# Attention values and softmax sums as concurrent 32-column strips of TensorE, with the in-loop projections in the same shape

**Trace summary.** The page is one execution under the profiler, slowest core; times in us unless marked ns, Lnnn a source line. Parts: engine busy times, 40 slices in busy tenths (PEclk is TensorE's granted clock), DMA queues, the critical chain, the costliest instruction groups (busy, mean ns, idle before and its releaser), DMA issues.

```text
span 1412.8 us, 22402 instructions; the slowest of 8 cores (1406.5 to 1412.8 us)
## 1 busy us (share of the span) xinstructions
PE 1318.8 (93%) x7272; PEld 597.4 (42%) x7272; DVE 603.5 (43%) x1339; ACT 743.3 (53%) x802; POOL 43.8 (3%) x66
## 2 busy tenths in 40 slices
PE   3899999999999999899999999999999998987997
PEld 1444444444444444544444444444444444332333
DVE  5736455464311112544353443443533534333545
ACT  1322221221111110067888888787888887888772
POOL 1000000010000002000000000000000000000000
PEclk9999999999999999999999999999999999999999
DMA  9433242424334442000000100000000000007885
GB/s 252 109 51 83 53 99 36 99 42 64 49 83 93 80 92 52 16 16 1 16 1 1 31 1 1 16 1 16 1 1 16 1 1 16 1 8 181 228 206 155
DMA packets 31245, 80.22 MB, mean 57 GB/s; under 512 B 3744, under 2 KB 3872, under 8 KB 31008
## 3 DMA queue, kind: packets, MB, share of 16 engines
q1 hardware_dynamic: 23184, 50.37, 12.6%
q0 software_dynamic: 7520, 28.31, 12.4%
q10 hardware_dynamic: 432, 0.10, 0.0%
HBM read 90.31 MB, written 16.78 MB: 76 GB/s over the span
## 4 chain that ended last, share of the span: by engine, by line
PE 82%; ACT 7%; issue 5%; DVE 4%; DMA 2%; DVEq 0%; ACTq 0%; POOL 0%; SPq 0%; POOLq 0%
PE sc L454 16%; PE av L559 14%; PE sc L538 10%; PE pf L496 10%; PE sc L478 8%; PE pf L504 8%; PE av L454 8%; ACT ex L639 5%; PE pf L525 4%; PE av L478 4%; DVE avs L805 1%; DMA wgu<-wgu 1%; ACT rs L626 1%; DMA xo<-x_own 1%; ACT xn L589 1%
## 5 line engine op out<-in xcount | busy, mean ns | idle before, releaser
L639 ACT ACTIVATE ex<-sc,bias 128x1024 bf16<-128x1024 f32 x544 | 578.8, 1113 | 198.7 <-PE sc L538 196.8
L559 PE MATMUL av<-ex,vv 128*128 128x512 bf16 (+3 forms) x1280 | 285.5, 349 | 17.6 <-DVE avs L805 9.8
L454 PE MATMUL sc<-xn,wgu 128*128 128x512 bf16 x1024 | 230.5, 383 | 7.2 <-ACT xn L589 4.0
L538 PE MATMUL sc<-qq,kk 64*128 64x512 bf16 (+3 forms) x1280 | 193.1, 351 | 25.5 <-ACT ex L639 23.6
L496 PE MATMUL pf<-xn,wqk_s 128*128 128x512 bf16 x768 | 195.0, 381 | 7.4 <-DVE vv L752 5.5
L559 PEld LDWEIGHTS av<-ex,vv 128*128 128x128 bf16 x1280 | 117.2, 98 | 139.8 <-issue 43.1
L454 PEld LDWEIGHTS sc<-xn,wgu 128*128 128x128 bf16 x1024 | 100.2, 99 | 127.9 <-issue 12.4
L504 PE MATMUL pf<-wv,xn 128*128 128x256 bf16 x1024 | 131.9, 273 | 3.7 <-DVE vv L752 3.6
L538 PEld LDWEIGHTS sc<-qq,kk 64*128 64x128 bf16 x1280 | 56.2, 93 | 174.1 <-issue 167.6
L606 ACT ACTIVATE tg<-sc 128x512 f32<-128x512 f32 x64 | 38.3, 598 | 164.4 <-PE sc L454 164.4
L454 PE MATMUL av<-xn,wgu 128*128 128x512 bf16 x512 | 117.4, 383 | 1.2 <-ACT xn L589 1.2
(11 more groups left out here) (63 smaller groups left out, 739.2 us busy)
## 6 DMA issues: line engine op xcount, KB each, us to landing
wgu<-wgu POOLq DMA_DIRECT2D x24, 512.0 KB, 6.5
xo<-x_own SPq DMA_DIRECT2D x16, 512.0 KB, 16.1
xr<-x_oth SPq DMA_DIRECT2D x16, 512.0 KB, 6.6
g_spill<-ag SPq DMA_DIRECT2D x32, 256.0 KB, 3.2
gs<-g_spill SPq DMA_DIRECT2D x32, 256.0 KB, 6.9
xs<-x_t SPq DMA_DIRECT2D x32, 256.0 KB, 7.1
out_t<-os SPq DMA_DIRECT2D x32, 256.0 KB, 5.2
wd<-wd POOLq DMA_DIRECT2D x8, 768.0 KB, 9.0
```

Source lines behind the costliest of these rows:

```text
L454: mm = tensor.matmul(dst, wgu[hc % 4][:, first + ec * 128:first + (ec + 1) * 128], xn_group(q)[:, ec, :], start=(ec == 0), stop=(ec == EC ...
L538: mm = tensor.matmul(sc[k % 2][:, hd * 512 + c0:hd * 512 + c0 + w], kk[p % 2][hd * 64:(hd + 1) * 64, slot * 128:(slot + 1) * 128], qq[p % ...
L559: mm = tensor.matmul(av[hd][:, q0:q0 + w], vv[p % 4][:, slot, hd * 64:hd * 64 + 128], ex[k % 4][:, hd * 512 + c0:hd * 512 + c0 + w], start ...
L639: scalar.activation(ex[k % 4][:], sc[k % 2][:], AF.Exp, scale=SM, bias=bias[:, NJ * p + j:NJ * p + j + 1]).then_inc(exp_done, 1)
```

**Old kernel.**

| | before |
|---|---|
| median of 3 executions | 1414.93 us (1414.31 to 1417.35) |
| span of the profiled execution, slowest core (core 7) | 1412.8 us |
| cores, from fastest to slowest | 1406.5 to 1412.8 us |
| mean granted clock, share of full | 0.992 to 0.996 |
| TensorE busy | 1318.8 us (93%), 7272 matmuls |
| ScalarE busy | 743.3 us (53%) |
| VectorE busy | 603.5 us (43%) |
| exponentials (L639) | 544, 1113 ns each, 578.8 us busy |
| value matmuls (L559) | 1280, 285.5 us busy |
| score matmuls (L538) | 1280, 193.1 us busy |
| key and query projections (L496) | 768, 195.0 us busy |
| value projections (L504) | 1024, 131.9 us busy |

**Task.**

```python
def reference(x, Wq, Wk, Wv, Wo, w_gate, w_up, w_down):
    xn = _layernorm(x, axis=-1)
    q = split_heads(xn @ Wq) + pos[None, None]        # 16 heads of 64
    k = split_heads(xn @ Wk) + pos[None, None]
    v = split_heads(xn @ Wv)
    scores = jnp.einsum('bhqd,bhkd->bhqk', q, k) * 1024 ** (-0.5)
    scores = jnp.where(causal_mask[None, None], m_inf, scores)
    out = jnp.einsum('bhqk,bhkd->bhqd', jax.nn.softmax(scores, axis=-1), v)
    s = out.transpose(0, 2, 1, 3).reshape(B, S, E) @ Wo
    gate = jnp.einsum('bsd,hd->bsh', xn, w_gate / 127)
    up = jnp.einsum('bsd,hd->bsh', xn, w_up / 127)
    g = _silu(jnp.einsum('bsh,dh->bsd', jax.nn.silu(gate) * up, w_down / 127))
    return x + s * g
```

**Patch.** The channels of values, and the rows of the output projection with them, are put in another order on the host: 32 channels of head 0, 32 of head 1, 32 of head 0, 32 of head 1. The values of a step are then four matmuls with 32 stationary columns each, which write the four 32-partition strips of one bank; strips 0 and 2 read head 0's exponentials, strips 1 and 3 head 1's. The ones columns in the values are gone, and with them the tiles' 192-element layout and the memsets of GpSimd. The softmax sums are matmuls of their own, with 32 columns of ones: both heads of an even step in strips 0 and 1 and those of the odd step beside it in strips 2 and 3 of a second bank. They come one batch after the values; VectorE adds the even and odd halves, and ScalarE does a logarithm of 64 partitions and two exponentials of 64. The exponentials have eight buffers, where they had four. Each projection matmul in the loop is four matmuls of 32 stationary columns; those before and after the loop stay at 128. Output projections in the last pair begin one or two batches later.

```diff
+    lanes = np.arange(E).reshape(NP, 2, 2, 32).transpose(0, 2, 1, 3).reshape(-1)
...
-        wv=np.ascontiguousarray(columns(Wv, 256)).reshape(NP // 2, 128, 2 * E),
-        wo=np.ascontiguousarray(Wo),
+        wv=np.ascontiguousarray(columns(Wv[:, lanes], 256)).reshape(NP // 2, 128, 2 * E),
+        wo=np.ascontiguousarray(Wo[lanes]),
...
+def opens(k):
+    return is_first(k) or (STEP[k][2] == 1)
+
+
+def closes(k):
+    return is_last(k) or is_last(k + 1)
...
-for _q, _at in ((0, 7), (1, 15), (2, 24)):
+for _q, _at in ((0, 8), (1, 16), (2, 26)):
...
-    ex = [at(f"ex{i}", H + 57344 + 2048 * i, [1024]) for i in range(4)]
-    vv = [halves(at(f"vv{i}", a, [NT * 192]), NT)
-          for i, a in enumerate((H + 65536, H + 77824, WR, H + 94208))]
+    ex = [at(f"ex{i}", H + 57344 + 2048 * i, [1024]) for i in range(8)]
+    vv = [halves(at(f"vv{i}", a, [NT * 256]), NT) for i, a in enumerate((H + 73728, TA))]
+    un = [at(f"un{i}", WR + 8192 + 2048 * i, [512], F32) for i in range(2)]
...
-    avs = [at(f"avs{i}", XR + 8192 + 2048 * i, [512], F32) for i in range(2)]
+    den = [at(f"den{i}", XR + 8192 + 2048 * i, [512], F32) for i in range(2)]
...
-        av = [e(nc.psum_tensor(f"av{i}", [128, 512], F32)) for i in range(2)]
+        av = e(nc.psum_tensor("av", [128, 512], F32))
+        sm = e(nc.psum_tensor("sm", [128, 512], F32))
...
-                for i in range(4):
-                    if i == 3:
-                        for par in range(2):
-                            gpsimd.wait_ge(g_spilled[par], 16 * 2 * EC)
-                    gpsimd.memset(vv[i][:, :, 64:128], 1.0).then_inc(ones_set, 1)
...
-                def fill(unit, half):
+                def fill(unit, half, strips):
                     n = UNIT[unit]
                     dst = pf[n % 2]
+                    lanes = [slice(32 * t, 32 * t + 32) for t in range(4)] if strips else [slice(0, 128)]
...
-                            mm = tensor.matmul(dst[:], wqk[:, first + ec * 128:first + (ec + 1) * 128],
-                                               xn_group(g)[:, ec, :], start=(ec == 0), stop=(ec == EC - 1))
+                            for lane in lanes:
+                                at0 = first + ec * 128
+                                mm = tensor.matmul(dst[lane, :], wqk[:, at0 + lane.start:at0 + lane.stop],
+                                                   xn_group(g)[:, ec, :], start=(ec == 0), stop=(ec == EC - 1))
                         if half == 1:
                             mm.then_inc(fill_full, 1)
...
-                            mm = tensor.matmul(dst[:, 0:256], xn_tile(c)[:, ec, :],
-                                               wv[duo % 2][:, ec * 256:(ec + 1) * 256],
-                                               start=(ec == 0), stop=(ec == EC - 1))
+                            for lane in lanes:
+                                mm = tensor.matmul(dst[lane, 0:256], xn_tile(c)[:, ec, lane],
+                                                   wv[duo % 2][:, ec * 256:(ec + 1) * 256],
+                                                   start=(ec == 0), stop=(ec == EC - 1))
...
-                            tensor.wait_ge(ones_set, min(4, 2 * (p // 2) + 2))
                         if block_of(k) >= 1:
-                            tensor.wait_ge(av_read, 2 * block_of(k))
+                            tensor.wait_ge(av_read, block_of(k))
                     tensor.wait_ge(exp_done, k + 1)
                     if masks_of(k):
                         tensor.wait_ge(masked, MASKED_BY[k])
                     for piece in pieces:
                         slot, q0, w, c0, _ = piece
-                        for hd in range(2):
-                            mm = tensor.matmul(av[hd][:, q0:q0 + w],
-                                               vv[p % 4][:, slot, hd * 64:hd * 64 + 128],
-                                               ex[k % 4][:, hd * 512 + c0:hd * 512 + c0 + w],
+                        for t in range(4):
+                            mm = tensor.matmul(av[32 * t:32 * t + 32, q0:q0 + w],
+                                               vv[p // 2 % 2][:, slot, p % 2 * 128 + 32 * t:p % 2 * 128 + 32 * t + 32],
+                                               ex[k % 8][:, t % 2 * 512 + c0:t % 2 * 512 + c0 + w],
                                                start=is_first(k), stop=is_last(k) and piece is pieces[-1])
                     mm.then_inc(av_done, 1)
 
+                def sums(ks):
+
+                    n = max(len(STEP[k][3]) for k in ks)
+                    for k in ks:
+                        if opens(k) and block_of(k) >= 1:
+                            tensor.wait_ge(sm_read, block_of(k))
+                    for idx in range(-n, 0):
+                        for k in ks:
+                            pieces = STEP[k][3]
+                            if idx < -len(pieces):
+                                continue
+                            _, q0, w, c0, _ = pieces[idx]
+                            for hd in range(2):
+                                t = 2 * (k % 2) + hd
+                                mm = tensor.matmul(sm[32 * t:32 * t + 32, q0:q0 + w], ones[:, 0:32],
+                                                   ex[k % 8][:, hd * 512 + c0:hd * 512 + c0 + w],
+                                                   start=opens(k), stop=closes(k) and idx == -1)
+                            if idx == -1:
+                                mm.then_inc(sm_done, 1)
+
                 for piece in FIRST:
                     for unit, half in piece:
-                        fill(unit, half)
+                        fill(unit, half, False)
                 for b in range(NBATCH):
                     scores(2 * b)
                     scores(2 * b + 1)
                     early = b >= 1 and is_last(2 * b - 2)
                     if early:
                         values(2 * b - 2)
+                    apart = b >= 2 and is_last(2 * b - 4)
+                    if apart:
+                        sums([2 * b - 4])
                     for unit, half in FILL[b]:
-                        fill(unit, half)
+                        fill(unit, half, STRIPS)
                     if b >= 1:
                         if not early:
                             values(2 * b - 2)
                         values(2 * b - 1)
+                    if b >= 2:
+                        sums([2 * b - 3] if apart else [2 * b - 4, 2 * b - 3])
                 values(NSTEP - 2)
                 values(NSTEP - 1)
+                sums([NSTEP - 4, NSTEP - 3])
+                sums([NSTEP - 2, NSTEP - 1])
...
-                def log_sum(blk, hd):
-                    if hd == 0:
-                        scalar.wait_ge(av_read, 2 * (blk + 1))
-                        if blk >= 1:
-                            scalar.wait_ge(ao_done, blk)
-                        scalar.activation(rs[0:64, :], avs[0][64:128, :], AF.Ln).then_inc(ln_done, 1)
-                    else:
-                        scalar.activation(rs[64:128, :], avs[1][0:64, :], AF.Ln).then_inc(ln_done, 1)
-
-                def reciprocal(blk):
-                    scalar.wait_ge(ln_done, 2 * (blk + 1))
-                    scalar.activation(rs[:], rs[:], AF.Exp, scale=-1.0).then_inc(rs_done, 1)
+                def log_sum(blk):
+                    scalar.wait_ge(sm_read, blk + 1)
+                    scalar.activation(den[blk % 2][0:64, :], den[blk % 2][0:64, :], AF.Ln).then_inc(ln_done, 1)
+
+                def reciprocal(blk, half):
+                    scalar.wait_ge(ln_done, blk + 1)
+                    if half == 0 and blk >= 1:
+                        scalar.wait_ge(ao_done, blk)
+                    scalar.activation(rs[64 * half:64 * half + 64, :], den[blk % 2][0:64, :], AF.Exp,
+                                      scale=-1.0).then_inc(rs_done, 1)
...
-                    if k >= 4:
-                        scalar.wait_ge(av_done, k - 3)
-                    scalar.activation(ex[k % 4][:], sc[k % 2][:], AF.Exp, scale=SM,
+                    if k >= 8:
+                        scalar.wait_ge(sm_done, k - 7)
+                    scalar.activation(ex[k % 8][:], sc[k % 2][:], AF.Exp, scale=SM,
                                       bias=bias[:, NJ * p + j:NJ * p + j + 1]).then_inc(exp_done, 1)
-                    for ago in (5, 6, 7):
-                        for last in (k - ago, k - ago + 1):
-                            if last >= 0 and last - last % 2 == k - ago and is_last(last):
-                                if ago == 5:
-                                    log_sum(block_of(last), 0)
-                                elif ago == 6:
-                                    log_sum(block_of(last), 1)
-                                else:
-                                    reciprocal(block_of(last))
-                log_sum(NP * NJ - 1, 0)
-                log_sum(NP * NJ - 1, 1)
-                reciprocal(NP * NJ - 1)
```

(105 more changed lines are left out.)

**Predicted.** TensorE's matmul order was taken to set the pace in seven of eight pairs. Saving 0.217 us in 238 batches (52 us), plus a few us of waits, less under 1 us for sums: net about 50, 1365 us, range 1328 to 1432.

**After the run.** About level: a run takes 0.34% more time than it did.

The changed kernel takes 1421.2 us (median of 18 executions), the one before 1415.11 us (18 executions); the ratio is 1.0034, with a 95% interval of 1.0025 to 1.0043. It is 0.3% slower. The forecast was 1365 us, faster.

The account below looks back on a forecast made before the run.

Parts of the forecast that it names:

- Three passes for four, if four strips stream together: Value and sum matmuls of two steps in the attention loop: three TensorE passes replace four, saving 0.217 us a batch, 52 us.
- ScalarE then goes to about 89% of the loop, so it seldom blocks it: Attention loop after the saving: ScalarE is busy about 89% and seldom holds TensorE up, so the 52 us show.
- One copy of a bank in place of two takes a few us of waits off: Block readout in the loop: one bank copy for two, with eight exponential buffers, saves a few us of waits.
- The term for the one bank: Block readout in the loop: the few us of waits saved by copying one bank in place of two.
- If a strip can't be fed faster than every 50 ns: In-loop v projections: each takes 1.6 us, 0.64 more, 61 us over 96; kernel 1430 us; slower given 0.22.
- the rival: Slow feeding of strips with their weight loads: 96 in-loop v projections cost 61 us more, 1430 us; slower given 0.22.
- The shape changes: Switches of TensorE's array shape in each loop batch: they stay at two, to and from the scores, so no added cost.

**Why the prediction was wrong.**

The main cause: TensorE became faster by what was forecast, but no longer set the pace of the loop. It stood 55.6 us for ScalarE's exponentials where it had stood 23.6, and 22.4 us for VectorE to empty the one bank of the sums. The forecast was a saving of one pass of 217 ns in each of the 238 batches of the first seven pairs, 52 us. With the normalisation left out and the exponentials halved, so that ScalarE seldom held TensorE up, regular batches took 2.17 us with the change and 2.38 without: the 0.21 is there. With the complete kernels the first seven pairs went from 668.1 to 670.1 us and the last from 102.4 to 106.6. Four steps of the argument are to be judged.

**"Three passes for four, if four strips stream together": right.** Four strips of 512 columns take 0.215 us. The Trainium skill (TensorE: Matmul & The Clock Gate, Part 3) gives 2.38 times for three column tiles of 512 columns, and this trace, in steady state, shows four tiles in the time of one.

**"ScalarE then goes to about 89% of the loop, so it seldom blocks it": the step that failed.** It compared busy shares and took the slower engine's as the pace. But two score buffers tie both engines into one chain over two batches: an exponential ends, 0.15 us later the odd step's scores start, TensorE does that batch's projection, values and sums until the next even scores (1.95 us with the change, 2.15 before), 0.55 us later ScalarE starts, and two exponentials take 2.12 us. That is 4.76 us for two batches, 2.38 each, where TensorE needs 2.17 and ScalarE 2.12. Before it was 4.97, or 2.49 each, for TensorE's 2.38. Only one of two batches' savings lies in the chain, so each regular batch gained 0.11 us and not 0.21. ScalarE went to 80% of the middle of the loop, not to 89. Over the loop, both times without normalisation: with exponentials halved the change gains 36.4 us, with whole exponentials 14.5. Most of these 22 us are the coupling; about 3 are the last pair's, and about 3 are gaps in the first three pairs in which TensorE had run out of instructions, which the kernel with halved exponentials lacks.

**"One copy of a bank in place of two takes a few us of waits off": wrong in sign.** VectorE now reads the block out in three operations of 0.69 us and not two, from one sums bank, and in a fixed order. At the short first block of a pair TensorE stood for it twice: batch 2 took 3.86 us for 2.39, since the masks lay behind the sums' readout, and batch 4 5.17 for 2.38, since the sums lay behind the scaling, which waited for ScalarE's reciprocal. Batch 3, in which the kernel before stood for its own readout, gave 2.28 us back (3.03 for 5.31), so the three batches together became 2.0 us longer, 14 us in seven pairs. Moving the readout ahead of the scaling shortened the loop by 17.8 us and made the kernel 1403.6 us, 0.9% faster than before the change. (That the masks hold batch 2 is read from the trace; no run moved them.) The normalisation as a whole turns a lead of 14.5 us in the loop into a lag of 6.0, 20.5 us, and the 17.8 are mostly the same loss: with the readout first batch 4 takes 3.14 us, and it took 3.56 with no normalisation and the old order. Without any normalisation batches 0 to 5 stay 2.2 us a pair behind the forecast, about 16 us. The Trainium skill (TensorEngine Tiling (Array Packing), PSUM Bottleneck) says that tiling speeds up TensorE but not the reading of PSUM. This case agrees: TensorE stood 2.53 us in one such batch, and the last of what it stood for was two reads of 0.69 us.

So from a full saving of 0.217 us in 272 batches, 59 us (238 were counted, 52): about 22 us less by the waits at the starts of pairs and in the last pair (36.4 are left), 22 less by the coupling and what comes with it, and 20.5 less by the normalisation. That gives the loop's loss of 6 us, which is the kernel's. The term for the one bank was forecast as a few us of gain.

**"If a strip can't be fed faster than every 50 ns": the rival was wrong as put, but had a point.** A strip of 256 columns every 27 ns was sustained. (Its price was put a little low: eight whole matmuls took 0.88 us and not 0.98, which holds a change of shape, so 50 ns a strip would be 0.72 us more a projection and not 0.64.) But in the last pair TensorE at times ran out of instructions, on the slowest core for up to 3.8 us. With the output projections as whole matmuls again that pair took 101 us where it had taken 101.6 to 113.2: 5 us on the median core, more on the slowest, which sets the metric. It is a smaller cause and lies within the sum above, not beside it. With all projections whole the kernel took 1428.1 us, so making the projections strips was a gain on balance and not why the change lost.

The shape changes stayed at two a batch, as forecast. A third one, in that same run with whole projections, made pairs 0 to 6 13 us longer. The Trainium skill (TensorEngine Tiling (Array Packing), Key Properties) says that a change of tiling mode drains TensorE. The trace agrees in so far as a third change costs 0.11 us where TensorE waits for nobody; 0.06 us a batch is left of it on average.

Still open: with ScalarE's block-end work placed behind odd steps the middle of each pair gained 1.6 us and its last batches lost as much (the kernel stayed at 1403.4 us). Two thirds of that loss are TensorE running out of instructions; why it does there is not settled. A second bank for the sums, and masks ahead of the readout at the start of a pair, were not tried.

**What to carry to other kernels.**

When two engines hand double buffers to each other, write down the chain through both (end of the one, latency, the other's work until the hand-over, latency) before crediting a saving: here the engine that was 95% busy gave only half of what it saved in a regular batch, and neither engine was full afterwards. When work moves to a single accumulator bank, look at what stands ahead of its readout in the reading engine's order, above all at the shortest block; it was worth 18 us here. And after a change that multiplies instructions look for gaps in which the engine waits for nothing, on the slowest core above all, and for the instruction packet that lands just before they end.

**What the runs showed of the hardware.**

- Four strips of 128x32, each with its own weight load, sustain the rate of one 128x128 matmul: 0.215 us for 512 columns, and 0.88 us for 32 strips of 256 columns with their 32 loads.
- Instructions can run out. In the loop of the changed kernel projections have gaps with nothing waited for, up to 3.8 us on the slowest core and 5.7 on another; gaps over 0.25 us (starts of neighbouring matmuls less their column time) add up to 7.6 us on the slowest core and 2.8 to 9.1 on the eight, and the kernel before has none. Each of the 23 gaps over 0.5 us on the eight cores ends 1.1 to 1.9 us after a 16 KB packet of the instruction queue has landed, and so do all 101 such gaps in five of the runs with strips (the block normalisation left out, exponentials halved besides, sums read out first, ScalarE's block-end work behind odd steps too, output projections whole). For the gap from 1324 to 1327 us above, the packet landed at 1325.4. The queue moved 124 packets (2.03 MB) after and 66 (1.08 MB) before. DMA traffic is not needed: at 884 to 887 us, where a gap of 1.3 us stands in the run with the activations behind odd steps, the other queues are nearly idle (1% of the 16 engines' time).
- Such a gap costs more than itself, because the clock falls with it: behind the gap from 1324 to 1327 us the granted clock is 0.52 for 3 us, and behind the one from 1345 to 1349 us it is 0.50 for 5 us. In the last pair's stretch with these gaps, after and then before (granted clock 0.90 and 1.00):

```profile
1320.00:1350.00 30.00, 22.37 (x329) 9.07 (x331) 11.21 (x22) 14.64 (x14) 0.00 (x0) 0.90 0.90 197
```

```profile
1320.00:1350.00 30.00, 28.85 (x156) 11.49 (x156) 14.81 (x29) 19.14 (x19) 0.00 (x0) 1.00 0.88 247
```
